# Causal attention inside a three-layer kernel: scores packed into full PSUM banks, with a new order of the side work

### What does this kernel compute?

```python
def attention(x, w_kv_down, w_kv_up, w_q, w_out):        # x: (2, 1024, 128)
    latent_kv = x @ w_kv_down                            # (2, 1024, 128)
    k, v = split(latent_kv @ w_kv_up)                    # 16 heads of 64 each
    q = x @ w_q
    att = einsum('bqhd,bkhd->bhqk', q, k) * 64 ** -0.5
    att = where(causal, att, -inf)
    y = einsum('bhqk,bkhd->bqhd', softmax(att), v)
    return y.reshape(2, 1024, 1024) @ w_out

x = x + 0.5 * ffn(layernorm(x))
x = x + attention(layernorm(x))
x = x + 0.5 * ffn(layernorm(x))
```

### Which lines change?

The twelve pieces of a head are packed into nine chunks, each of which fills a whole bank of 512 columns: (0,1) shares one with (0,3), (0,2) with (1,6), and (1,5) with (1,7). ScalarE and GpSimd then do one instruction of 512 columns a chunk. Scores have three banks instead of two, and values follow three chunks behind instead of four. There is a second set of `QM` and `KM`. The query projection is done one slot earlier, in the second head of the pair before the last, and the key projection in the first head. All the side products (both projections, transposes of the outputs, output products) share the one bank `ps_ms`; before, two banks took them. All twelve row-maximum products are in the first six chunks, two for each chunk.

```diff
-CHUNKS = [(Q, j, max(j * P, Q * 512), (Q + 1) * 512 - max(j * P, Q * 512)) for Q in range(2) for j in range(4 * Q + 4)]
+CHUNKS = [[(0, 0, 0, 512, 0)],
+          [(0, 1, 128, 384, 0), (0, 3, 384, 128, 384)],
+          [(0, 2, 256, 256, 0), (1, 6, 768, 256, 256)],
+          [(1, 0, 512, 512, 0)],
+          [(1, 1, 512, 512, 0)],
+          [(1, 2, 512, 512, 0)],
+          [(1, 3, 512, 512, 0)],
+          [(1, 4, 512, 512, 0)],
+          [(1, 5, 640, 384, 0), (1, 7, 896, 128, 384)]]
...
+DONE_AT = (3, NC)
...
-MAX_AT = [2, 2, 1, 2, 1, 2, 1, 1, 0, 0, 0, 0]
+MAX_AT = [2, 2, 2, 2, 2, 2, 0, 0, 0]
-LAG = 4
-RF = 4
+LAG = 3
+RS = 3
+RF = 6
 RP = 6
...
-        QM = [sb(f"QM{s}", [P, T], FP16) for s in range(2)]
-        KM = [sb(f"KM{s}", [P, T], FP16) for s in range(2)]
+        QM = [[sb(f"QM{g}{s}", [P, T], FP16) for s in range(2)] for g in range(2)]
+        KM = [[sb(f"KM{g}{s}", [P, T], FP16) for s in range(2)] for g in range(2)]
...
-        ps_st = banks[0:2]
-        ps_mx = banks[2:4]
-        ps_pv = banks[4:6]
-        ps_pr = banks[6]
+        ps_st = banks[0:3]
+        ps_mx = banks[3:5]
+        ps_pv = banks[5:7]
+        ps_ms = banks[7]
...
-        PROJECT_AT = [3, 4, 5, 6]
-        COPY_Y_AT = 2
-        OUT_AT = [8, 10]
-        MAX_DONE_AT = 7
-        SPLIT_MAX_AT = 6
-        TURN_MAX_AT = 10
+        MAX_DONE_AT = 5
+        SPLIT_MAX_AT = 4
+        TURN_MAX_AT = 7
+        K_AT = (0, 2)
+        TURN_Y0_AT = 4
+        OUT0_AT = 6
+        TURN_Y1_AT = 0
+        OUT1_AT = 2
+        Q_AT = (4, 6)
...
-        def slot_scalar(act, n, s, last=False):
+        def slot_scalar(act, n, s, more_q=True, more_k=True):
             for t in range(NC + 1):
+                k = NC * (2 * n + s) + t
+                if s == 0 and more_k and t - 1 in K_AT:
+                    high_k(act, n + 1, K_AT.index(t - 1))
+                if s == 1 and more_q and t - 1 in Q_AT:
+                    high_q(act, n + 2, Q_AT.index(t - 1))
                 if t < NC:
                     act.wait_ge(st_ps, k + 1)
                     wait(act, pl_done, k - RF + 1)
-                    act.activation(Pf[:, t % RF, 0:cols], ps_st[t % 2][:, o:o + cols], ACT.Exp,
+                    act.activation(Pf[:, (NC * s + t) % RF, :], ps_st[t % RS][:, :], ACT.Exp,
                                    bias=c["lnscale"][:, 0:1], scale=unscale[:, 0:1]).then_inc(exp_done, 1)
...
+        def project_k(pe, n, half, bank=ps_ms):
+            if half == 0:
+                pe.wait_ge(wk_in, 32 * n + 32)
+                pe.wait_ge(ql_done, 2 * n + (1 if isinstance(n, int) and n == 0 else 2))
...
+            else:
+                pe.wait_ge(kl_done, 2 * n + 1)
...
         def scores(pe, n, g, s, t):
-            wait(pe, exp_done, k - 1)
+            wait(pe, exp_done, k - RS + 1)
+            for Q, j, q0, cols, off in CHUNKS[t]:
+                out = ps_st[t % RS][:, off:off + cols]
...
         def turn_y(pe, n, half):
             pe.wait_ge(y_done, 4 * n + 3 + half)
...
+            if half == 0:
+                pe.wait_ge(kl_done, min(2 * n + 6, 2 * NB) if static else 2 * n + 6)
+                wait(pe, o_done, 2 * n)
             else:
+                pe.wait_ge(o_done, 2 * n + 1)
...
         def slot_tensor(...):     # as before: scores(t), row maxima, values(t - LAG), then:
+                if s == 0 and more_k and t in K_AT:
+                    project_k(pe, n + 1, K_AT.index(t))
+                if s == 0 and not first and t == TURN_Y0_AT:
+                    turn_y(pe, n - 1, 0)
+                if s == 0 and not first and t == OUT0_AT:
+                    out_product(pe, n - 1, 0)
+                if s == 1 and not first and t == TURN_Y1_AT:
+                    turn_y(pe, n - 1, 1)
+                if s == 1 and not first and t == OUT1_AT:
+                    out_product(pe, n - 1, 1)
+                if s == 1 and more_q and t in Q_AT:
+                    project_q(pe, n + 2, Q_AT.index(t))
                 if t == TURN_MAX_AT and not last:
                     turn_max(pe, nn, ns)
...
```

More of the change, by code:

```diff
@@ L933, in attention_phase @@
         stacks_set = sem("stacks_set")
[L934 to L937, removed]
+        wq_in = sem("wq_in")
+        wk_in = sem("wk_in")
+        q_ps = sem("q_ps")
+        k_ps = sem("k_ps")
+        qh_done = sem("qh_done")
+        kh_done = sem("kh_done")
+        ql_done = sem("ql_done")
+        kl_done = sem("kl_done")
         qk_stack = [sem("qk_stack_a"), sem("qk_stack_b")]
@@ L1001, in halves_of, with load_wk @@
+            def load_wk(n):
+                for part, whole in enumerate((wqk_h, wqk_l)):
+                    sp.dma_start(wpk[:, part, :].bitcast(FP32), whole[:, 1, bass.ts(n % NP, P)].bitcast(FP32)).then_inc(wk_in, 16)
             def halves_of(s):
                 return (slice(0, HS), slice(HS, P)) if s == 0 else (slice(HS, P), slice(0, HS))
[L1004 to L1020, removed]
+            def build_q(n, g, more):
+                sp.wait_ge(ql_done, 2 * n + 2)
+                if more:
+                    load_wq(n + 1)
+                wait(sp, st_ps, NC * (2 * n - 2))
+                for s in range(2):
+                    own, other = halves_of(s)
+                    sp.dma_start(QQ[g][s][own, :], QH[own, :]).then_inc(qk_stack[s], 16)
+                    sp.dma_start(QQ[g][s][other, :], QL[own, :]).then_inc(qk_stack[s], 16)
+                    sp.dma_start(QM[g][s][own, :], QH[own, :]).then_inc(qm_stack[s], 16)
@@ L1022, in pair, with build_k @@
+            def build_k(n, g):
+                sp.wait_ge(kl_done, 2 * n + 2)
+                for s in range(2):
+                    own, other = halves_of(s)
+                    sp.dma_start(KK[g][s][own, :], KH[own, :]).then_inc(qk_stack[s], 16)
+                    sp.dma_start(KK[g][s][other, :], KH[own, :]).then_inc(qk_stack[s], 16)
+                    sp.dma_start(KM[g][s][own, :], KL[own, :]).then_inc(qm_stack[s], 16)
             def pair(n, g, more):
-                build_qk(n + 1, 1 - g)
+                build_q(n + 1, 1 - g, more)
+                build_k(n + 1, 1 - g)
@@ L1025, in pair @@
                 if more:
-                    load_weights(n + 2)
-                for s in range(2):
-                    build_qm(n + 1, s)
+                    load_wk(n + 2)
             sp.wait_ge(wl_done, 4)
-            load_weights(0)
+            load_wq(0)
+            load_wk(0)
             sp.wait_ge(filled, 4)
-            for s, rows in ((0, slice(HS, P)), (1, slice(0, HS))):
-                sp.dma_start(QM[s][rows, :], zero_rows[:, :]).then_inc(stacks_set, 16)
-                sp.dma_start(KM[s][rows, :], fill[:, :]).then_inc(stacks_set, 16)
@@ L1037, in _ @@
[L1037 to L1041, removed]
+            for g in range(2):
+                for s, rows in ((0, slice(HS, P)), (1, slice(0, HS))):
+                    sp.dma_start(QM[g][s][rows, :], zero_rows).then_inc(stacks_set, 16)
+                    sp.dma_start(KM[g][s][rows, :], fill).then_inc(stacks_set, 16)
+            sp.wait_ge(stacks_set, 128)
+            build_q(0, 0, True)
@@ L1056, in slot_pool @@
         def slot_pool(pool, n, s, last=False):
-            for t, (Q, j, q0, cols) in enumerate(CHUNKS):
+            for t in range(NC):
                 k = NC * (2 * n + s) + t
@@ L1093, in _, with high_q @@
                 slot_pool(pool, NB - 1, s, last=(s == 1))
-        def slot_scalar(act, n, s, last=False):
+        def slot_scalar(act, n, s, more_q=True, more_k=True):
             for t in range(NC + 1):
+                k = NC * (2 * n + s) + t
[3 more added lines that the diff above has]
+                    high_q(act, n + 2, Q_AT.index(t - 1))
                 if t < NC:
-                    Q, j, q0, cols = CHUNKS[t]
-                    k = NC * (2 * n + s) + t
                     act.wait_ge(st_ps, k + 1)
                     wait(act, pl_done, k - RF + 1)
-                    o = q0 % 512
-                    act.activation(Pf[:, t % RF, 0:cols], ps_st[t % 2][:, o:o + cols], ACT.Exp,
+                    act.activation(Pf[:, (NC * s + t) % RF, :], ps_st[t % RS][:, :], ACT.Exp,
                                    bias=c["lnscale"][:, 0:1], scale=unscale[:, 0:1]).then_inc(exp_done, 1)
                 if t >= 1:
[L1106 to L1116, removed]
+                    act.wait_ge(exp_done, k)
+                    wait(act, pv_ps, k - RP)
+                    act.activation(Ph[:, (NC * s + t - 1) % RP, :], Pf[:, (NC * s + t - 1) % RF, :], ACT.Copy).then_inc(ph_done, 1)
+        def high_q(act, n, half, bank=ps_ms):
+            act.wait_ge(q_ps, 2 * n + half + 1)
+            if half == 0:
                 for s in range(2):
@@ L1119, in high_part, with high_k @@
                     wait(act, qm_stack[s], 32 * n)
-            dst = (QH, KH)[part // 2]
-            act.activation(dst[:, part % 2 * 512:(part % 2 + 1) * 512], ps_proj[part % 2], ACT.Copy,
```

(122 more changed lines are left out.)

174 lines of the change are left out of this document (91 added, 83 removed).

### What did one profiled run look like?

How to read it: one execution, slowest core, us unless ns; L and a number is a source line. 1 busy time by engine, 2 the same in 40 slices (tenths; PEclk the granted TensorE clock), 3 DMA queues, 4 the chain that set the end, 5 groups by cost and what they waited for, 6 DMA issues and landing times. The chain is left out here.

```text
span 927.7 us, 25748 instructions
## 1 busy us (share of the span) xinstructions
PE 765.4 (82%) x7194; PEld 554.0 (60%) x7225; DVE 667.2 (72%) x2017; ACT 665.5 (72%) x1455; POOL 568.0 (61%) x672
## 2 busy tenths in 40 slices
PE   4889999106979999999999999999999776999980
PEld 4756777104645666666566666666566565667760
DVE  3858888455967777777777777777777357788873
ACT  2356777224879898989988998989899633667761
POOL 4357776232057776778677877678678625577751
PEclk9999999657999999999999999999999955899995
DMA  9111111433121223213231223213220080111115
GB/s 276 45 33 46 45 45 42 105 94 71 43 69 41 54 70 79 61 34 75 68 79 34 57 68 79 48 42 77 70 68 12 1 272 16 34 45 46 48 33 144
DMA packets 54463, 61.93 MB, mean 67 GB/s; under 512 B 8512, under 2 KB 34384, under 8 KB 54416
## 3 DMA queue, kind: packets, MB, share of 16 engines
q1 hardware_dynamic: 49424, 51.12, 21.4%
q0 software_dynamic: 4992, 10.23, 4.1%
HBM read 23.13 MB, written 8.26 MB: 34 GB/s over the span
## 5 line engine op out<-in xcount | busy, mean ns | idle before, releaser
L1061 POOL TENSOR_TENSOR at_Pl<-at_Pf,at_Ph 128x512 f16<-128x512 f32 (+3 forms) x384 | 344.9, 917 | 121.0 <-ACT at_Ph L1110 119.2
L1103 ACT ACTIVATE at_Pf<-at_bank,lnscale,at_unscale 128x512 f32<-128x512 f32 (+3 forms) x384 | 258.5, 673 | 47.1 <-PE at_bank L1213 26.8
L1110 ACT ACTIVATE at_Ph<-at_Pf 128x512 f16<-128x512 f32 (+3 forms) x384 | 196.7, 522 | 0.0
L1228 PE MATMUL at_bank<-at_V,at_Ph 128*128 (+1 forms) x1152 | 149.6, 193 | 12.7 <-POOL at_Pl L1061 10.3
L1357 DVE CUSTOM_DVE_ANT_0 at_mx_masked<-at_bank,maskrow 128x128 bf16<-128x128 f32 (+3 forms) x256 | 122.1, 487 | 40.4 <-PE at_bank L1190 39.4
L1230 PE MATMUL at_bank<-at_V,at_Ph 128*128 (+1 forms) x1152 | 145.7, 194 | 0.0
L1232 PE MATMUL at_bank<-at_V,at_Pl 128*128 (+1 forms) x1152 | 144.7, 195 | 0.0
L1205 PE MATMUL at_bank<-at_QQ,at_KK 128*128 128x512 f16 (+3 forms) x384 | 126.3, 329 | 14.7 <-ACT at_Pf L1103 14.4
L1228 PEld LDWEIGHTS at_bank<-at_V,at_Ph 128*128 128x128 f16 x1152 | 108.6, 98 | 47.5 <-POOL at_Pl L1061 25.2
L1209 PE MATMUL at_bank<-at_QM,at_KM 128*128 128x512 f16 (+3 forms) x384 | 125.4, 326 | 1.1 <-DVE at_QM L1391 1.1
L1230 PEld LDWEIGHTS at_bank<-at_V,at_Ph 128*128 128x128 f16 x1152 | 107.7, 97 | 18.4
(11 more groups left out here) (242 smaller groups left out, 1577.3 us busy)
## 6 DMA issues: line engine op xcount, KB each, us to landing
at_KK<-at_KH SPq DMA_DIRECT2D x64, 128.0 KB, 2.4
f_W<-in_L_ffn_W_dram SPq DMA_DIRECT2D x2, 2048.0 KB, 15.0
f_Yk<-y_rows SPq DMA_DIRECT2D x8, 512.0 KB, 6.0
at_QQ<-at_QH SPq DMA_DIRECT2D x32, 128.0 KB, 2.4
at_QQ<-at_QL SPq DMA_DIRECT2D x32, 128.0 KB, 2.4
at_QM<-at_QH SPq DMA_DIRECT2D x32, 128.0 KB, 2.3
at_KM<-at_KL SPq DMA_DIRECT2D x32, 128.0 KB, 2.4
xn_rows<-f_xn SPq DMA_DIRECT2D x4, 512.0 KB, 10.7
```

The lines of the kernel that those rows point to most:

```text
L1061: pool.tensor_tensor(Pl[:, t % RP, 0:cols], Pf[:, t % RF, 0:cols], Ph[:, t % RP, 0:cols], ALU.subtract).then_inc(pl_done, 1)
L1103: act.activation(Pf[:, t % RF, 0:cols], ps_st[t % 2][:, o:o + cols], ACT.Exp, bias=c["lnscale"][:, 0:1], scale=unscale[:, 0:1]).then_inc(e ...
L1110: act.activation(Ph[:, (t - 1) % RP, 0:cols], Pf[:, (t - 1) % RF, 0:cols], ACT.Copy).then_inc(ph_done, 1)
L1228: pe.matmul(out, Ph[:, t % RP, b:b + P], V[:, bass.ds(at + HS, HS + 1)], start=first, stop=False, skip_group_check=True)
```

### How fast was the old version?

| | before |
|---|---|
| time, median of 3 runs | 929.07 us (928.67 to 929.84) |
| the profiled execution: its time, its span | 929.5 us, 927.7 us |
| attention loop, first to last start of a value product | 263.8 to 735.8 us |
| granted TensorE clock in the loop, 400 to 460 us | 1.00 |
| busy in the whole span: PE, DVE, ACT, POOL | 82%, 72%, 72%, 61% |

### What was predicted before the run?

The prediction took the attention loop as bound by ScalarE plus hand-offs. ScalarE's saving and a third score bank, less a part given back, were taken as 0.85 us a head, 32 x 0.85 = 27 us: 902 us, range 884 to 919 us.

### Did it help?

The edit cost 3.1% of the run time.

| | before | changed |
|---|---|---|
| time, median of 4 runs | 929.04 us (928.67 to 929.84) | 958.26 us (956.37 to 959.22) |
| ratio, with its 95% interval | | 1.0311 (1.0293 to 1.0329) |
| profiled execution: its span | 927.7 us | 956.3 us |
| first to last start of a value product | 263.8 to 735.8 us | 267.8 to 764.7 us |
| loop, between those two | 472.0 us | 496.9 us |

The change makes the kernel 29 us slower. Of the 28.6 us by which the span grew, 24.9 us lie in the attention loop and 4 us ahead of it. The granted TensorE clock in the loop is 1.00 as before.

A forecast was written before the change was run, and what follows sets the result against it.

The forecast's parts named there:

- the part that is given back: Attention loop: one bank for side products, values three chunks behind and twelve early row maxima return some gain; no size given.
- 1.2 us a head of gain: Attention loop: three fewer exponentials and copies a head cut ScalarE's busy time from 13.3 to about 12.1 us.
- the third score bank: Attention loop: an added bank for score products should take some of the waits between TensorE and ScalarE; no size given.
- the way to end slower: Attention loop: side-bank chain stops TensorE about 1.7 us a head, loop grows 0.5 us a head, 945 us; slower: chance 0.09.
- Bound by ScalarE plus hand-offs: Attention loop, 14.75 us a head: ScalarE's busy time, 13.3 us, plus waits between it and TensorE set the time.
- something like 13 us: Attention loop: TensorE's work a head, said to stay the same and become the second limit.
- Ahead of the loop: Before the attention loop (and after it): no more than 2 us change either way.

The follow-up runs named there:

- the packing alone: Kernel before with nine packed chunks and row maxima crowded into the first six, two score banks, projections at chunks 1 to 4: 968.63 us, ratio 1.0425.

### Why was the prediction wrong?

**The main cause.** The attention loop is TensorE's own instruction stream, about 385 us of products in both kernels, plus the waits in that stream. The loop grew by 24.9 us, from 472.0 to 496.9 us: the waits grew by 26.4 us, from 86.0 to 112.4 us, and TensorE's own time fell by 1.5 us. The change took away the waits for score banks (21.7 to 0.7 us) and 12 us ahead of value products, and put in more: ahead of the query projection 4.4 to 28.6 us, ahead of the output product 3.6 to 15.8 us, ahead of the second score product, which needs the shift from the row maxima, 0.6 to 16.4 us. All three are waits for VectorE. The eight side products of a pair of heads (projections, transposes of the outputs, output products) share one PSUM bank, most of them two chunks apart, and each must be read out by VectorE, often after ScalarE, before the next may start; VectorE does up to two row-maximum reductions of up to 0.69 us first. TensorE takes its instructions in order, so score products behind such a wait come late as well, and ScalarE stands idle. This much is shown by taking links away. With reductions of 128 columns at most the changed kernel took 907.12 us instead of 958.26 us, while the same edit took only 11 us off the kernel before (917.96 us). With a second bank for the side products it took 941.28 us, and with VectorE's readouts ahead of the reductions of the same chunk 942.78 us.

**The step that failed: the part that is given back.** The prediction added 1.2 us a head of gain (ScalarE's busy time) to something for the third score bank, let the shared side bank and the crowded row maxima "give a part back", and took 0.85 us a head as the sum. So it put what is given back at little more than 0.35 us a head, without working it out. The runs showed 52 us, 1.6 us a head, in the three waits above, and 6.3 us more ahead of the row-maximum products. Against them stood a gain of 33 us, 1.0 us a head: 21.0 us of TensorE's waits ahead of the first score products and 11.6 us ahead of the value products. The mechanism was named: as the way to end slower the prediction gave this very chain through the side bank, 1.7 us a head and 945 us. That such a path got a chance of 0.09 was a fault of the sizes and not bad luck. Part of them was on the page (reductions of 687 ns, two of up to that for each chunk of about 1.6 us), and VectorE's queue in the six crowded chunks was called nearly full. For the output products the distance could be read off the diff: in the kernel before, a transpose and the output product that reads it lay nine chunks or more apart (transposes at chunk 1 of each head, output products at chunks 8 and 10 of the second); in the changed one they are two chunks apart. For the projections it could not: two projections into the same bank were two chunks apart before as well, with 4.4 us of waits ahead of the query projection, so there the distance alone isn't the cause. The Trainium skill, Perfetto Trace Analysis, section Optimizing Tensor Performance, advises to rotate independent matmul groups through different PSUM banks so that reading one out overlaps the products of the next; the run with two side banks agrees, with 17 us.

**"Bound by ScalarE plus hand-offs" held in the main before the change, and not after it.** The relief itself came as forecast: ScalarE's busy time was to fall from 13.3 to about 12.1 us a head, and it is 12.1 (its 46.93 us of 60 in the changed kernel, times 496.9 / 32 = 15.5 us a head). In the kernel before, ScalarE's 13.3 us a head were indeed more than TensorE's own 12.1 (386 us over 32 heads, from the distances between starts; the prediction had "something like 13 us"). Of TensorE's 86 us of waits there, 21.7 us were ahead of a first score product, where the exponential frees the bank, and 34.9 us ahead of value products, whose operands come from ScalarE by way of GpSimd, which itself stood 114.4 us for ScalarE's copies. That is 57 us, and the change took 33 us off it. But the forecast carried the premise over to the changed kernel, where 61 us of the 112 us of waits are the three for VectorE, which was busy 45.50 of 60 us before. An engine with that much to spare still decided the time, through the moment at which its results came. The Trainium skill, Perfetto Trace Analysis, section Identifying the Most-Contended Engine, calls the engine with the highest occupancy the one to optimise first, and says that TensorE's matmul occupancy is not a good measure of how close it is to the roofline, because pipelined instructions look smaller in the trace. That it is no good measure holds here, but it errs the other way: TensorE showed 53.90 us busy of 60 in the changed kernel, where waits are over a fifth of the loop (112 of 497 us).

**The third score bank.** It was to take some of the waits. With two score banks and all else as in the changed kernel, the time was 957.76 us against 958.26: nothing. With two banks TensorE's waits ahead of the first score products were no longer than with three, 0.7 us over the loop, so there was nothing left for a third to take.

**Ahead of the loop.** I expected no more than 2 us either way; the first value product starts 4 us later. The query projection of the second pair now lies there, and there are twice as many DMAs that set up the stacks. Which of the two costs what was not tried.

**What stays open.** The edits of the changed kernel that leave nothing out give back at most 17 of the 29 us. Four packed orders (two side banks; readouts first; both; the packing in the old order of the side work, with the row maxima crowded) end at 937 to 943 us, none below the 929 us of the kernel before. The packing by itself isn't shown to be harmful, nor to be good: each of these orders had a wait of its own, and the last of them, at 937.36 us, lost 23.5 us to the shift rows, 9.6 us to a DMA that stacks the key parts, and up to 12 us to a lower clock. Only with the short reductions is the packed kernel ahead, 907.12 us against 917.96. Of the 12 us that are left with two side banks and readouts first, some 4 us lie ahead of the loop and 7 us in it. That those 7 us come from two reductions in each of six chunks, instead of a looser spread, is argued from the 34 us of waits ahead of row-maximum products, and no run spread them. Nor was it tried by itself that values follow three chunks behind instead of four; the waits ahead of the value products fell, from 34.9 to 23.3 us.

### What carries over to other kernels?

When two engines hand work back and forth, don't take the busier one's instruction count as the time: list the waits of the in-order stream that everything passes through, by who ends them, and credit a change only with the waits that it removes there. For every PSUM bank (or buffer) that is shared, count how many steps lie between the product that fills it and the next that wants it, and sum what stands ahead of the readout in the queue of the engine that reads it out; moving that readout ahead of unrelated work gained as much here (15.5 us) as a second bank (17 us), and both together no more than one. When the loss and the gain come from the same small steps, and only the gain was worked out, the sum isn't worth a chance of nine in ten.

### What did the runs show of the hardware that was not expected?

The granted TensorE clock in the loop was not 1.00 in all kernels, and the sum of TensorE's waits doesn't tell in which. With the packing alone it was lower (118 us of waits, single ones up to 2.9 us), and still so with the projections one chunk later (some 86 us of waits, about as many as in the kernel before, single ones up to 1.6 us). In the changed kernel, with 112 us of waits but none of TensorE's own above 1.1 us in the loop, it was 1.00 from 268 us on. Busy time by engine of the packing alone (clock in the third column from the right):

```profile
340.00:420.00 80.00, 70.98 (x853) 49.66 (x850) 55.46 (x149) 60.04 (x97) 52.95 (x55) 0.96 0.22 53
```

and of the packing alone with the projections one chunk later:

```profile
500.00:580.00 80.00, 72.58 (x874) 50.48 (x872) 57.41 (x153) 65.35 (x105) 55.50 (x58) 0.96 0.25 58
```

These are means over 80 us; in a finer cut the clock is at its full level but for short stretches at the lower one. In the last kernel TensorE stood 1.57 us for the shift rows until 394.09 us, and 0.68 us more, until 395.21 us, for a stacking DMA; the granted clock was 1.00 up to 395.0 us and 0.50 from there to 398.4 us. The longest single waits go with the lower clock in these three kernels; no run tried that by itself.
